# Weighted values and router logits in column tiles of 32 tokens

### What does this kernel compute?

```python
# layers 0 and 1, attention with 16 heads of width 8 (layer 1 shown)
attn = jax.nn.softmax(attn, axis=-1)
x = jnp.einsum('bhqk,bhkd->bqhd', attn, v).reshape(B, Nq, Cq)
...
# all four layers, router (layer 1 shown)
logits = xf @ router_w.T + experts_bias
rw, sel = jax.lax.top_k(logits, K)
```

### What does the change do?

A visit of the weighted values makes four products for each head pair in place of two, each for 32 tokens, into its own quarter of the output partitions. The logits of the routers make four products for each tile of tokens in place of one, likewise for 32 tokens each. The moving operands, the results and their places, and all semaphores stay as they are.

```diff
+def quarter(x):
+
+    return slice(P // 4 * x, P // 4 * (x + 1))
...
         for j in range(HP):
-            for y in range(2):
-                last = mm(bank[O_SMALL[i]][half(y), j * n:(j + 1) * n], V.pT[i][:, j, half(y)],
-                          K.vd[p][:, TG * g + i, y, j, :], start=True, stop=True)
+            for z in range(4):
+                last = mm(bank[O_SMALL[i]][quarter(z), j * n:(j + 1) * n], V.pT[i][:, j, quarter(z)],
+                          K.vd[p][:, TG * g + i, z // 2, j, :], start=True, stop=True)
...
     for i in range(TG):
-        last = mm(front[:, i * E:(i + 1) * E], yT[:, i * P:(i + 1) * P], K.rcol[p], start=True, stop=True)
+        for z in range(4):
+            last = mm(front[quarter(z), i * E:(i + 1) * E], yT[:, i * P:(i + 1) * P][:, quarter(z)], K.rcol[p],
+                      start=True, stop=True)
...
     for i in range(TG):
-        last = mm(K.bank[LOGITS3[g]][:, i * E3:(i + 1) * E3], yT[:, i * P:(i + 1) * P], K.rcol[p], start=True, stop=True)
+        for z in range(4):
+            last = mm(K.bank[LOGITS3[g]][quarter(z), i * E3:(i + 1) * E3], yT[:, i * P:(i + 1) * P][:, quarter(z)],
+                      K.rcol[p], start=True, stop=True)
```

### Where does the old version spend its time?

How to read it: one execution, slowest core, us unless ns; L and a number is a source line. 1 busy time by engine, 2 the same in 40 slices (tenths; PEclk the granted TensorE clock), 3 DMA queues, 4 the chain that set the end, 5 groups by cost and what they waited for, 6 DMA issues and landing times.

```text
span 246.8 us, 5542 instructions; the slowest of 8 cores (244.9 to 246.8 us)
## 1 busy us (share of the span) xinstructions
PE 230.8 (94%) x1985; PEld 189.8 (77%) x1985; DVE 188.7 (76%) x675; ACT 108.1 (44%) x251; POOL 109.2 (44%) x161
## 2 busy tenths in 40 slices
PE   5899998998999999999999999999999999988991
PEld 5547667877976999879998989988897788577671
DVE  3875599867989678896789767868677768985975
ACT  2377764622144621426223443226533962295150
POOL 7581236088315863555442354563012843621511
PEclk9999999999999999999999999999999999999998
DMA  6998844670009300067500500020000000000000
GB/s 136 244 342 280 294 136 156 167 177 3 1 31 224 94 3 1 6 166 252 210 0 3 173 3 0 0 87 3 3 3 1 0 4 0 0 3 0 3 22 23
DMA packets 6851, 20.05 MB, mean 81 GB/s; under 512 B 1700, under 2 KB 2664, under 8 KB 6440
## 3 DMA queue, kind: packets, MB, share of 16 engines
q1 hardware_dynamic: 6824, 19.70, 27.3%
HBM read 19.34 MB, written 0.35 MB: 80 GB/s over the span
## 4 chain that ended last, share of the span: by engine, by line
PE 80%; DVE 5%; DMA 4%; ACT 4%; POOL 4%; issue 2%; SPq 0%; POOLq 0%; DVEq 0%; ACTq 0%
PE ps L1735 16%; PE ps L1714 13%; PE ps L1715 13%; DMA work<-c_scratch 3%; PE ps L756 3%; PE ps L932 3%; PE ps L915 2%; PE ps L923 2%; POOL work L1818 2%; PE ps L809 2%; PE ps L1185 2%; PE ps L1144 2%; PE ps L2138 2%; PE ps L2194 1%; DMA c_scratch<-cw_rows 1%
## 5 line engine op out<-in xcount | busy, mean ns | idle before, releaser
L1818 POOL TENSOR_TENSOR work<-work 128x256 f32<-128x256 f32 x64 | 45.5, 729 | 50.3 <-DMA work<-c_scratch 26.6
L1782 ACT ACTIVATE work<-ps 128x256 f32<-128x256 f32 x88 | 33.0, 383 | 55.7 <-PE ps L1715 55.6
L1735 PE MATMUL ps<-raw,work 128*128 128x128 f32 x352 | 47.3, 277 | 0.6 <-POOL work L1818 0.6
L1831 DVE SCALAR_TENSOR_TENSOR work<-work,ps 128x256 f32<-128x256 f32 x88 | 36.4, 415 | 14.1 <-ACT work L1782 13.7
L1735 PEld LDWEIGHTS ps<-raw,work 128*128 128x128 f32 x352 | 44.4, 192 | 3.0 <-POOL work L1818 1.0
L1714 PE MATMUL ps<-yT_expert,raw 128*128 128x256 f32 x144 | 43.9, 387 | 0.3 <-DVE work L1838 0.3
L1715 PE MATMUL ps<-yT_expert,raw 128*128 128x256 f32 x144 | 42.8, 379 | 0.0
L1838 DVE SCALAR_TENSOR_TENSOR work<-work,ps 128x256 f32<-128x256 f32 x88 | 36.6, 417 | 2.1
L1715 PEld LDWEIGHTS ps<-yT_expert,raw 128*128 128x128 f32 x144 | 27.4, 190 | 3.7
L1714 PEld LDWEIGHTS ps<-yT_expert,raw 128*128 128x128 f32 x144 | 23.3, 190 | 4.2 <-DVE work L1838 2.1
L688 POOL TENSOR_TENSOR raw<-raw,minus_half 128x2 f32<-128x2 f32 (+3 forms) x11 | 8.8, 798 | 27.0 <-DVE raw L720 15.4
(11 more groups left out here) (275 smaller groups left out, 428.1 us busy)
## 6 DMA issues: line engine op xcount, KB each, us to landing
work<-c_scratch SPq DMA_DIRECT2D x24, 256.0 KB, 5.7
raw<-in_experts SPq DMA_DIRECT2D x3, 1152.0 KB, 15.1
raw<-in_experts SPq DMA_DIRECT2D x4, 768.0 KB, 10.9
raw<-in_experts SPq DMA_DIRECT2D x2, 960.0 KB, 12.7
w_x<-in_w_x SPq DMA_DIRECT2D x1, 896.0 KB, 17.6
w_c<-in_w_c SPq DMA_DIRECT2D x1, 576.0 KB, 6.8
raw<-in_experts_up SPq DMA_DIRECT2D x1, 512.0 KB, 9.5
raw<-in_experts_down SPq DMA_DIRECT2D x1, 512.0 KB, 10.8
```

What stands on the lines that cost most here:

```text
L1735: last = nc.tensor.matmul(d_bank[:, i * P:(i + 1) * P], prod[:, i * P:(i + 1) * P], weight(K, p, j, 2), start=j == 0 and i == 0, stop=j == ...
L1782: act.activation(V.th[n % 3], K.bank[up_bank(p, g, j)][:, 0:GC], ACT.Tanh, scale=0.5).then_inc(K.th_ready.sem, 1)
L1818: pool.tensor_tensor(prod, prod, V.c[:, r, :], ALU.mult).then_inc(K.hid_made.sem, 1)
L1831: dve.scalar_tensor_tensor(out=V.gate[n % 2], in0=V.th[n % 3], scalar=1.0, in1=bank[:, 0:GC], op0=ALU.add, op1=ALU.mult).then_inc(K.gate_m ...
```

### How fast was the old version?

| | |
|---|---|
| Median time | 248.65 us (three runs, 248.27 to 287.74) |
| Profiled execution | 248.6 us, span 246.8 us on its slowest core |
| Granted TensorE clock, mean per core | 0.994 to 1.000 |
| TensorE busy | 230.8 us, 94% of the span |
| VectorE / ScalarE / GpSimd busy | 76% / 44% / 44% |
| Chain that ended last | TensorE 80%, VectorE 5%, DMA 4%, ScalarE 4%, GpSimd 4% |
| Weighted values, L932 | 256 matmuls 128x18, stationary 128*64 (rows*columns), 8.9 us busy, eight visits |
| Router logits, L1659 and L2142 | 24 and 8 matmuls, stationary 128*128; 3.3 and 1.0 us busy |
| Scores of layer 2, L1153 | 128 matmuls 64x64, stationary 64*64, 2.3 us busy |

### What was expected?

TensorE, busy 94% of the span, was taken as the bound; 1.6 us from weighted values and 0.3 us from routers, some 1.9 us, three quarters reaching the end (-1.4 us), gave 247.2 us, range 245.3 to 249.6.

### Faster or slower?

Slower: a run takes 1.4% more time than it did.

| | before | after |
|---|---|---|
| Median time | 248.27 us (247.99 to 287.74, five runs) | 251.91 us (250.7 to 252.25, five runs) |
| Ratio, 95% interval | | 1.0138 [1.0107, 1.017] |
| Span of the slowest core, profiled execution | 246.8 us | 249.8 us |
| Spans of all cores | 244.9 to 246.8 us | 243.9 to 249.8 us |
| Granted TensorE clock per core | 0.994 to 1.000 | 0.981 to 0.998 |

The account below looks back on a forecast made before the run.

Parts of the forecast that it names:

- what sets the rate: Weighted-values visits: the tile's own period, not the sequencer, sets the pace; visits take 0.83 us, saving 1.6 us over eight.
- 13 ns taken: Weighted-values visits: time per instruction, chosen as the middle between 10 ns estimated and a possible sequencer stop at 17 ns.
- 10 ns estimated from the load times: Weighted-values visits: a 32-column tile period near 38 ns over four groups, giving a 0.64 us visit, 0.4 us saved.
- the 1.9 us that TensorE was to save: Weighted-values and router visits on TensorE: 1.6 us and 0.3 us saved, some 1.9 us in all.
- The part that reached the end: Whole kernel: about three quarters of some 1.9 us reaches the end, -1.4 us, since other engines' chains cover the rest.
- The router: Eight router visits: 0.34 to 0.21 us each, next product slowed 0.20 us instead of 0.11; net -0.04 each, 0.3 in all.
- The rival way to a slower kernel: Both visit kinds: 17 ns sequencer floor (+0.4 us), router entry and exit 0.2 us each (+1.6 us); no own chance given.

### Why was the prediction wrong?

The prediction was 247.2 us, within 245.3 to 249.6 us, and faster than before; the measured time was 251.91 us against 248.27 us, slower by 1.4%.

**The main cause.** In the second weighted-values visit of A1's second group (the second layer's attention, second pair of token tiles) TensorE ran out of instructions, which reach it in packets of 16 KB. It stood still for 0.81 to 3.85 us, depending on the core, with one of the visit's 64 matmuls left, until 0.96 to 1.50 us after such a packet had been transferred; and on the five cores where the pause was 1.90 us or more, the granted clock fell to 0.50 for some microseconds (on two of them already inside the pause), which cost core 1 another 2.45 us. The packet was late because of 2.8 MB of expert weights, issued on core 1 from 108.6 us on, which together held its DMA engines at 90.9% from 115 to 119 us. With those loads held back until the visit was done, and nothing else altered, the kernel took 246.04 us: 5.9 us less than with the change alone. The same hold in the kernel before gave 248.38 us, no gain.

**Where the piece ends decides.** With only the weighted values in 32-column tiles, the routers left alone, the kernel took 246.12 us and had no pause in that visit, since 72 fewer instructions ahead of it moved the end of the piece (the 16 KB of one packet) behind the visit. With 72 instructions of padding put back at the first router, whose results nobody used, it took 252.11 us and all cores paused at the very same matmul, though part of that time was lost in other pauses at 30 us. So it is neither the 32-column burst by itself nor the router's tiles that cost the time. The routers' tiles alone gave 247.95 us.

**The step that failed: what sets the rate.** The prediction said that the tile's own period sets the rate of small products, not the sequencer, and summed tile periods only. Inside a visit no sequencer floor showed, and the pace was better than forecast: the 64 matmuls follow each other every 0.67/64 = 10.5 ns, against 13 ns taken and 10 ns estimated from the load times, and a visit lasts 0.67 us instead of 1.04, not 0.83. What the sum lacked was the supply of instructions. It counted that a visit's instructions double and never asked where they come from: 64 matmuls and 64 weight loads are half of a piece of 256 instructions, used up in 0.67 us. The term put at nothing was worth 5.9 us, three times the 1.9 us that TensorE was to save. The trace of before held the queue and the loads at the same place. Its page (queue: packets, MB, share) and its windows (length, busy us of PE, PEld, VectorE, ScalarE and GpSimd, granted clock, DMA share, GB/s) have:

```profile
q8 instruction: 16, 0.26, 0.4%
...
115.00:120.00 5.00, 5.00 (x57) 4.44 (x56) 2.55 (x8) 2.34 (x6) 1.96 (x3) 1.00 0.94 361
```

**The part that reached the end: right in kind.** Three quarters of what TensorE saves was to reach the end. Eight visits save 8 x 0.37 = 3.0 us on TensorE; 248.21 - 246.12 = 2.1 us of it reached the end with the visits alone, 0.7 of it.

**The router: nearly right.** A gain of 0.04 us for each visit was forecast, from a shorter visit and a dearer switch back to whole tiles. With the routers' tiles alone the visit fell from 0.34 to 0.24 us, and the four matmuls behind it rose from 0.55 to 0.64 us, 0.01 us together. Over the kernel the routers gave 0.1%, with an interval that reaches no change.

**The rival way to a slower kernel** named the sequencer's floor at 17 ns and the cost of switching tiles, about 250.7 us. It lies near the measured time, but neither mechanism made the loss: matmuls came every 10.5 ns, and the router's tiles, switch included, cost nothing in sum.

The Trainium skill, "Runtime: NRT & Kernel Launch", section "Instruction fetch mechanics", says that instruction fetch is hidden because instructions are dispatched more slowly than they are filled in. Here it was not hidden, by 0.81 to 3.85 us on every core; the measurement decides.

What stays open: when the sequencer asks for a piece is not in the trace, only when the packet is moved. From the packets' times the request cannot be told apart from its wait in the queue. Nor did any run let a piece end at this place with the visit at its old pace. So it is shown that the loads and the place of the piece's end make the pause, and only argued that the denser visit adds to it: with only the weighted values changed and padding at the start, core 1 also stopped for 0.69 us at 30.76 us, behind matmuls of 128-column tiles.

### What carries over to other kernels?

When small products are split to run in parallel tiles, count their instructions as well as their time: an f32 product is four instructions, and a stretch that uses up half a piece of instructions in under a microsecond needs the next piece to be there already. Look in the DMA view for the packets of the instruction queue and for bulk loads that run at the same time, and hold those loads back if their data isn't needed soon. A pause marked "issue" that starts at the same instruction on every core, but lasts differently, is its sign; and since its place moves with the instructions added ahead of it, a small edit elsewhere can bring it or take it away, as 72 instructions did here.

### What did the runs show of the hardware?

- Matmuls with 32-column stationary tiles over four column groups follow each other every 10.5 ns (64 in 0.67 us, and 0.56 us or 8.9 ns apart from the first start to the last), and on one group every 1.30 us / 36 = 36 ns (the single-column padding at the start). The page of the Trainium skill "TensorE: Matmul & The Clock Gate", section "Wait — 56ns, not 53.3ns?", gives about 25 ns from start to start as a floor for any small matmul; the four-group visits here went below it.
- TensorE goes on 0.96 to 1.50 us after the late packet's transfer has ended, on all eight cores with the whole change: on core 0 the packet starts between 113 and 114 us and TensorE goes on at 115.72 us; on core 4 it starts between 116 and 117 us and TensorE goes on at 118.84 us (a pause of 3.85 us from 114.99 us).
- The length of the pause alone does not tell whether the clock falls. With the whole change, it kept 1.00 in the weighted-values visit behind 0.81, 0.95 and 1.12 us and fell behind 1.90 us and more. With only the weighted values changed and 72 instructions of padding at the first router, core 6 fell to 0.50 after 1.13 us of pause at 30 us, and core 7 kept 1.00 after 2.09 us.
- With only the weighted values changed and 36 single-column matmuls at 7 to 9 us, the granted clock of core 2 was 1.00 from 5 to 10 us, with TensorE called busy for 4.86 of the 5 us, and then 0.57 and 0.50 in the next two stretches of 5 us; four other cores did the same, and the kernel took 256.49 us. Without that padding all eight cores kept 1.00 there. A row that calls TensorE busy does not say that its clock will hold.
